# Issuing every other expert piece of the ring from ScalarE's DMA queue

**Trace summary.** How to read it: one execution, slowest core, us unless ns; L and a number is a source line. 1 busy time by engine, 2 the same in 40 slices (tenths; PEclk the granted TensorE clock), 3 DMA queues, 4 the chain that set the end, 5 groups by cost and what they waited for, 6 DMA issues and landing times.

```text
span 214.7 us, 3525 instructions; the slowest of 8 cores (210.2 to 214.7 us)
## 1 busy us (share of the span) xinstructions
PE 188.0 (88%) x1337; PEld 128.8 (60%) x1337; DVE 98.4 (46%) x264; ACT 66.3 (31%) x158; POOL 58.0 (27%) x86
## 2 busy tenths in 40 slices
PE   3959999999999999897899999999495599779992
PEld 2647698888888778575763323526330285546881
DVE  4358712777749999875423222311800130001833
ACT  2167450342243355675200120171321000000322
POOL 1209380049834676883010000000000000000314
PEclk9999988999999999999999999999999589999999
DMA  6999999999469379999992999999999999970002
GB/s 122 285 317 342 331 343 342 318 339 343 156 182 261 148 267 290 305 343 323 267 281 85 279 284 324 321 331 345 343 343 343 348 350 305 298 298 2 0 0 98
DMA packets 11797, 56.90 MB, mean 265 GB/s; under 512 B 1266, under 2 KB 3076, under 8 KB 6532
## 3 DMA queue, kind: packets, MB, share of 16 engines
q1 hardware_dynamic: 11780, 56.68, 81.6%
HBM read 56.15 MB, written 0.52 MB: 264 GB/s over the span
## 4 chain that ended last, share of the span: by engine, by line
PE 51%; DMA 29%; DVE 6%; POOL 5%; issue 4%; ACT 3%; SPq 1%; POOLq 0%; DVEq 0%
DMA slot<-in_experts 16%; DMA half<-in_experts 12%; PE bank L1196 10%; PE bank L1442 6%; PE bank L1232 5%; PE bank L1282 3%; PE bank L1241 3%; PE bank L1364 3%; POOL small L472 2%; PE bank L1370 2%; PE bank L1305 2%; PE bank L1320 2%; PE bank L1253 1%; DMA cst<-in_cst 1%; PE bank L1229 1%
## 5 line engine op out<-in xcount | busy, mean ns | idle before, releaser
L1442 PE MATMUL bank<-slot,small 128*1 128x512 f32 x232 | 27.2, 607 | 4.9 <-DMA slot<-in_experts 4.9
L1196 PE MATMUL bank<-wx 128*128 128x512 f32 (+1 forms) x108 | 25.2, 377 | 2.4 <-DVE wx L835 1.6
L549 POOL TENSOR_TENSOR slots<-small,cst 128x128 f32<-128x128 f32 x2 | 0.8, 413 | 89.1 <-ACT small L781 89.1
L1196 PEld LDWEIGHTS bank<-wx 128*128 128x128 f32 x108 | 18.3, 188 | 6.5 <-issue 2.7
L1442 PEld LDWEIGHTS bank<-slot,small 128*1 128x1 f32 x232 | 5.3, 83 | 22.9 <-issue 15.2
L1364 PE MATMUL bank<-cst 128*128 128x128 f32 x135 | 18.6, 278 | 0.5 <-DVE small L1088 0.5
L472 POOL TENSOR_TENSOR small<-small 128x2 f32<-128x2 f32 (+1 forms) x19 | 13.9, 731 | 15.9 <-DVE small L817 7.7
L1364 PEld LDWEIGHTS bank<-cst 128*128 128x128 f32 x135 | 15.0, 143 | 4.8 <-issue 4.6
L1067 DVE COPY slots<-bank 128x512 f32<-128x512 f32 x4 | 2.8, 692 | 31.4 <-PE bank L1442 31.4
L1282 PE MATMUL bank<-wo,q 128*128 128x256 f32 x64 | 16.2, 384 | 0.1
L507 POOL TENSOR_TENSOR q<-q,st 128x256 f32<-128x256 f32 (+1 forms) x12 | 11.8, 993 | 15.9 <-DVE st L873 15.7
(11 more groups left out here) (252 smaller groups left out, 325.4 us busy)
## 6 DMA issues: line engine op xcount, KB each, us to landing
slot<-in_experts SPq DMA_DIRECT2D x41, 1024.0 KB, 21.3
half<-in_experts SPq DMA_DIRECT2D x12, 512.0 KB, 18.9
slots<-in_wqkv SPq DMA_DIRECT2D x3, 512.0 KB, 8.1
x<-in_x SPq DMA_DIRECT2D x4, 256.0 KB, 7.4
slot<-in_experts SPq DMA_DIRECT2D x2, 512.0 KB, 21.9
wo<-in_wo SPq DMA_DIRECT2D x1, 512.0 KB, 11.1
result<-slots SPq DMA_DIRECT2D x4, 128.0 KB, 1.7
dwq<-in_d_wq SPq DMA_DIRECT2D x1, 256.0 KB, 8.7
```

The source lines that it names most:

```text
L1196: ins = nc.tensor.matmul(dst, wt[:, k, cols], r[:, k], start=n == 0, stop=n == 3 * KC - 1)
L1442: ins = nc.tensor.matmul(bank[2 * w + n][32 * j:32 * j + 1], hcur[:, part, e:e + 1], mats[j // 2][:, j % 2], start=part == 0, stop=part == ...
```

**Timings so far.**

| what | value |
|---|---|
| time, median of 3 runs | 220.73 us (219.54 to 220.91) |
| the profiled execution: its time, its span on the slowest core | 217.81 us, 214.7 us |
| spans of the 8 cores | 210.2 to 214.7 us |
| busy: TensorE, VectorE, ScalarE, GpSimd | 88%, 46%, 31%, 27% |
| moved by DMA, mean rate | 56.90 MB, 265 GB/s |
| chain that ended last: TensorE, DMA, VectorE, GpSimd | 51%, 29%, 6%, 5% |
| SyncE waits for `piece_used` of up pieces (line 362 on line 1442) | 17.8 us in 12 waits |

**Task.**

```python
o = q + _mha(q, x, x, ...)                       # 16 slots gather from the sequence
h = _layernorm(o.reshape(B, E, S, D), ...)       # E = 16, S = 1
u = silu(einsum('besd,edf->besf', h, e_W1) + e_b1)
g = silu(einsum('besd,edf->besf', h, e_Wg) + e_bg)
y = einsum('besf,efd->besd', u * g, e_W2) + e_b2  # D = 256, F = 1024
o = o + y.reshape(Bx, NS, D)
out = _mha(x, o, o, ...)                         # rows read from the slots
```

**Patch.** The loading of one piece becomes a function that takes the queue. SyncE issues the pieces 25, 27, ..., 47; ScalarE issues 26, 28, ..., 46 at fixed places between its own work, each behind its wait for `piece_used`. The places in memory, the waits of TensorE and the bytes are as before.

```diff
--- before.py
+++ after.py
@@ -348,22 +348,25 @@
             b, i = p // PER, p % PER
             return (proj_out, 2 * CH * b + i + 1) if i < 2 * CH else (val_made, BJ * b + i - 2 * CH + 1)
 
+        def load_piece(queue, n):
+            g, w = MATRICES[n // 4]
+            at_ = SLOT_OF[n]
+            earlier = [i for i in range(n) if SLOT_OF[i] == at_]
+            if earlier:
+
+                queue.wait_ge(piece_used, earlier[-1] + 1)
+            source = a["experts"][(3 * g + w) * 4 + n % 4]
+            if n < PIECES - 1 and whole[at_] is not None:
+                queue.dma_start(whole[at_], source).then_inc(piece_in[at_], 16)
+                return
+            first_in = piece_half if n == PIECES - 1 else piece_in[at_]
+            queue.dma_start(halves[at_][0], source[:, 0:HALF]).then_inc(first_in, 16)
+            queue.dma_start(halves[at_][1], source[:, HALF:PIECE]).then_inc(piece_in[at_], 16)
+
         @block.sync
         def _(sp):
             def piece(n):
-                g, w = MATRICES[n // 4]
-                at_ = SLOT_OF[n]
-                earlier = [i for i in range(n) if SLOT_OF[i] == at_]
-                if earlier:
-
-                    sp.wait_ge(piece_used, earlier[-1] + 1)
-                source = a["experts"][(3 * g + w) * 4 + n % 4]
-                if n < PIECES - 1 and whole[at_] is not None:
-                    sp.dma_start(whole[at_], source).then_inc(piece_in[at_], 16)
-                    return
-                first_in = piece_half if n == PIECES - 1 else piece_in[at_]
-                sp.dma_start(halves[at_][0], source[:, 0:HALF]).then_inc(first_in, 16)
-                sp.dma_start(halves[at_][1], source[:, HALF:PIECE]).then_inc(piece_in[at_], 16)
+                load_piece(sp, n)
 
             def x_load(u):
                 sp.dma_start(x[:, TJ * u:TJ * (u + 1)], a["x"][u].rearrange("(j p) d -> p j d", p=P)).then_inc(x_in[u], 16)
@@ -452,7 +455,9 @@
             sp.dma_start(c_wk, a["c_wk"]).then_inc(late_in, 16)
             sp.wait_ge(os_done, 1)
             sp.dma_start(cq_raw, a["c_wq"]).then_inc(cq_in, 16)
-            pieces(PIECES - SLOTS)
+
+            for n in range(SLOTS, PIECES, 2):
+                piece(n)
             for j in range(OJ):
                 sp.wait_ge(f_res, j + 1)
                 sp.dma_start(out[j], y_tile[j]).then_inc(res_out, 16)
@@ -745,12 +750,22 @@
                     act.wait_ge(qh_done, m + 1)
                     nc.scalar.activation(qh[:, m], bank[6 + m], ACT.Identity, bias=cbq_c[:, m:m + 1]).then_inc(qh_made, 1)
 
+            def ring_pieces(*which):
+                for n in which:
+                    load_piece(act, n)
+
+            ring_pieces(26)
             up_out(0)
+            ring_pieces(28, 30)
             silu_exp(0)
+            ring_pieces(32, 34)
             up_out(1)
+            ring_pieces(36, 38, 40, 42)
             down_out(0)
             silu_exp(1)
+            ring_pieces(44)
             up_out(2)
+            ring_pieces(46)
             own_rows()
             down_out(1)
             silu_exp(2)
```

**Outcome.** Change in run time: +1.2%.

The changed kernel takes 220.22 us (median of 4 runs, 219.16 to 221.88) where the kernel before took 220.13 us (216.7 to 220.91) on the same chip. The ratio is 1.0125, with a 95% interval of 1.0065 to 1.0185: the change makes the kernel slower, by about 2.7 us. On two further chips the same kernel came out at 1.0175 (1.0094 to 1.0256) and 1.0108 (1.0054 to 1.0162).

A forecast was written before the change was run, and what follows sets the result against it. The prediction took the transfers of pieces 25 to 47 to bound the kernel, with no bytes or waits removed. Weighing up to 1.3 us less against 1.2 us more, it took 0.4 us off: 220.3 us, range 217.5 to 223.3 us.

The forecast's parts named there:

- the prediction of no change: Whole kernel: 220.3 us forecast, with chance 0.56 of a time within 1% of the kernel before.
- the transfers bound the stage: Experts' weights, pieces 25 to 47: from 150 to 170 us the 16 DMA engines are 1.01 and 0.99 busy.
- a second queue moves no more bytes: Pieces 25 to 47: engines are already full at 351 and 338 GB/s, so a second queue does not help.
- the ring: Pieces 25 to 47 of the experts' weights, 23 of 1,024 KB that don't fit on chip at first; 70 us claimed.
- what can move is the order of landing: Last pieces: 46 lands beside 45, leaving 47 alone behind it, for up to 1.3 us less.
- the other outcome: End of the experts' weights: 46 and 47 land together at 192.8 us, for 1.2 us more.
- the end of the transfers: Last pieces: engines, only 0.54 busy in the last 4 us, are done by about 192.5 us.
- Its sum for the transfers: Pieces 25 to 47: issue start, first latency, 23 pieces at 3.05 us and slower stretches give 190 to 192 us.
- ScalarE held by a full queue: ScalarE's thirteen issues: copies and exponentials about 12 us late, partly absorbed by TensorE's idle 7.8 us, for 225 us; slower by over 1%: 0.22.
- the forecast of 0.4 us less: Whole kernel: 0.4 us taken off, between up to 1.3 us less and 1.2 us more from the order of landing.

**Why the prediction of no change was wrong.**

Times into the stage are counted from a core's first matmul on the experts' up weights; the stage lasts until the matmul that reads the last down result. A piece lands when its second half does. Unless a core is named, these are means over the eight cores of one traced execution.

**The cause.** The change costs 1.1 to 1.8% because the last pieces of weights, 44 to 47, no longer land one by one in the order in which TensorE uses them. On the first chip 46 landed 3.3 us later than before, and the stage grew by 3.8 us, from 80.2 to 84.0. Before, piece 46 landed 2.7 us ahead of 47; with two queues it was 0.4 us ahead, and 44 came beside 45, 71.6 us into the stage on the chip of the comparison that follows. With pieces 44 to 47 back on one queue and the others still on two, 44 landed at 69.6 us, 46 led 47 by 2.8 us, and the ratio to the kernel before fell on one chip from 1.0108 to 1.0025, which can't be told from no change. With one queue throughout and only 46 and 47 exchanged, the time went from 220.1 to 223.0 us.

**That the transfers bound the stage, and that a second queue moves no more bytes: right.** The 16 engines were 0.99 to 1.01 busy in the middle of the ring in both kernels, at 351 and 338 GB/s before and 334 and 332 GB/s after on the cores looked at. With most of the ring on two queues and the tail in order the time was that of the kernel before. The Trainium skill, page DMA: Bandwidth & Descriptors, section Issuing engines are not separate DMA queues, says that transfers from different engines run on the same 16 engines and interleave, and that only issue time is saved; the trace agrees.

**That what can move is the order of landing: right, and the step on it failed.** The prediction counted 11 pieces on ScalarE's queue and 12 on SyncE's and said: "so 46 should land beside 45 and leave 47 alone behind it: up to 1.3 us less". What came was 46 beside 47, within 0.7 us on all eight cores, and 44 beside 45, within 1.7 us. On three of the cores the pairs stand from the start of the ring: SyncE's first piece, 25, issued 0.9 us ahead of 26, lands nearly by itself, at 8.6 us on one of them, and the odd piece is spent there; then 26 lands with 27 (16.1 and 16.7 us), and so on to 46 with 47 (79.2 and 79.4 us). On the other five the pieces up to 42 land one by one, mostly about 3 us apart, as on one queue. Then 43 comes 1.8 to 2.1 us behind 42, and 44 only 6.1 to 7.2 us behind 43. Pieces 44 to 47 go as halves with rows of 4 KB, the ones before as rows of 8 KB, and while 43 and 44 were both under way the queues moved 27 packets each in one microsecond, but 0.22 MB for 43 and 0.11 MB for 44. That this uneven share closed the gap is read from the trace; no run changed the size of the rows. The Trainium skill, page DMA: Bandwidth & Descriptors, section Queues, rings and completion order, says that each engine takes turns between the queues that have work for it; the trace agrees, with its 27 packets from each.

**That the other outcome costs only 1.2 us: mis-sized.** The prediction did name 46 and 47 landing together, at 192.8 us, and priced it at 1.2 us. It had taken the end of the transfers for 192.5 us from a mean busy share; issue and time to landing put piece 47 of that core at 194.1 us, so landing together is worth 2.6 us there. The mean over the cores is 46 landing 3.3 us later (76.1 to 79.4), of a stage that is 3.8 us longer. Its sum for the transfers, 116.3 + 2 + 70 + 2 = 190.3 us, was short as well: on that core the first piece of the ring landed 6.7 us after its issue, and the 22 others took 3.23 us each and not 3.05. It also looked at 46 alone. 44 was 4.3 us later, and from 44 on TensorE has 8.7 us of serial matmuls and padding: when the changed kernel's SyncE issued 47 only after 44 was used, so that 46 came at 74.7 us, the stage still took 81.6 us, not 80.2.

**The clock, which the prediction left out.** In the slowest core TensorE stood idle for 3.39 us before piece 44, and the granted clock in the 4 us from 190 to 194 us was 0.62, so part of it at 1.2 GHz and not 2.4: sixteen matmuls took 1.89 us in place of 1.04, and twelve of padding 2.82 in place of 1.53. The first three steps behind the wait took 6.41 us, and 3.61 us at full clock. Not all of these 2.8 us reached the end: at full clock TensorE would have waited for 46, which landed at 193.7 us and was begun at 194.57, so the low clock cost about 0.9 us on that core, an estimate from these two times. On the two cores whose clock held from piece 44 on, the stage took 83.5 and 83.6 us, still 3.0 and 4.4 us longer than on the same cores before.

**ScalarE held by a full queue: it happened, and did not cost.** The prediction's strongest way to a slower kernel was that a full queue holds ScalarE, so that its copies come late by about 12 us. It took SyncE for held from 151.22 us on, where single issues of SyncE show it from 129.18 us. In the changed kernel ScalarE's hold was there, but shorter: one issue took 5.77 us on the slowest core, and over the cores ScalarE came to its own rows 31.1 to 35.2 us into the stage where it had been 27.5. TensorE waited 4.25 us for a copy because of it. But TensorE then waited again, 3.39 us, for piece 44, which would have been late without it. With ScalarE's issue of piece 46, its last, moved behind its copies, so that nothing held them, and the order left wrong, the ratio was 1.0106 beside 1.0108. It isn't harmless in itself: with the order right and a longer artificial hold the ratio was 1.0095, and on the core looked at TensorE came to piece 44 after it had landed.

**The time itself.** The median, 220.22 us, lies beside the forecast 220.3 us, but that is luck: the two medians, 220.13 and 220.22 us, show no cost where the ratio is 1.0125, and the forecast of 0.4 us less rested on an order of landing that did not come.

**What stays open.** On the first chip 47 landed 1.1 us later than before (78.8 to 79.9 us); on another it landed 1.0 us earlier than with the tail in order. And why the kernel with the tail in order took 0.990 of the time on one chip, a ratio of two executions each, and 1.0025 on another was not tried.

**What to carry to other kernels.**

When transfers bound a stage and their data is used one after the other, a second queue gives no rate and can take the order away: here the last four pieces landed in pairs, and the earlier ones of a pair came late by a piece's time or a little more (3.3 and 4.3 us). Keep the last pieces in one queue, in the order of use, and count the serial work behind each of them, not behind the last alone. Landings are worked out from issue time and time to landing; a mean busy share of a window doesn't show when the last byte comes.

**What the runs showed of the hardware.**

- An issue stalls the engine that makes it when its queue has about ten of these transfers under way. On the slowest core of the kernel before, SyncE's 15 issues of over 1.5 us in the ring began with 11 or 12 transfers not landed, the issued one counted, and ended with 10 or 11. ScalarE in the changed kernel stood 5.77 us in an issue with ten of its thirteen not yet landed; an issue into a queue with room took 0.33 us. Halves of 512 KB and wholes of 1,024 KB, both of 128 rows, counted alike.
- Two queues that both have work take turns by packets, not by bytes: 27 packets each in one microsecond, 0.22 MB in rows of 8 KB and 0.11 MB in rows of 4 KB. The last pieces of either, 46 and 47, were in their queues for 49 to 53 us and landed within 0.7 us of each other on all cores.
